# Local attention: turned weights loaded and values moving, outputs scaled after the product and turned back by PE

### What is the reference?

```python
def local_attention(q, k, v):           # 8 heads of 64, windows of 64 tokens
    ...
    bk, bv = (look_around(bk), look_around(bv))      # own window and the one before: 128 keys
    sim = jnp.einsum('bhwid,bhwjd->bhwij', bq, bk)
    mask = (i < j) | (i > j + WINDOW) | (j == -1)
    sim = jnp.where(mask, -jnp.finfo(sim.dtype).max, sim)
    attn = jax.nn.softmax(sim, axis=-1)
    out = jnp.einsum('bhwij,bhwjd->bhwid', attn, bv)
...
def _layer(x, wqkv, qs, ksc, wo, lg, lb, w1, b1, w2, b2):
    ...
    q = l2norm(q) * qs
    k = l2norm(k) * ksc
    q, k = rotary_xpos(q, k)
    o = local_attention(q, k, v)
    x = x + o @ wo
    ...                                  # layer norm, up, gelu gate, down
```

### Which lines change?

The weights are turned as they come from exp, not multiplied by 1/sum; GpSimd's multiplication is gone. In the value products the operands change places: the turned weights are loaded and the values move, so outputs come out by tokens. VectorE multiplies them by 1/sum as it reads them from bank 2 (128x512, into the first half of the tile's own weights), TensorE turns that in four 128x128 blocks into bank 0, and ScalarE's take_o reads there. 1/sum is taken in three small instructions, which put the heads in the order of the outputs. Since bank 0 is also the bank of the q projection, k is projected ahead of q, and q waits for take_o. On ScalarE the fourth aside piece of a slot moves ahead of take_o; on TensorE the turn stands behind the fourth aside piece. The hunk that declares the new signals (o_norm, o_turned; p_norm is dropped) is left out.

```diff
--- before.py
+++ after.py
@@ -562,14 +562,14 @@
                     cols = h_s[:, i * P:(i + 1) * P]
                     if i:
                         pe.wait_ge(rotated.sem, rotated.at(li, i))
+                    mm(ps[:, 1, :], cols, wk, start=True, stop=True).then_inc(qk_tile.sem, 1)
+                    if i >= 3:
+                        pe.wait_ge(o_sb.sem, o_sb.at(li, i - 2))
                     mm(ps[:, 0, :], cols, wq, start=True, stop=True).then_inc(qk_tile.sem, 1)
-                    mm(ps[:, 1, :], cols, wk, start=True, stop=True).then_inc(qk_tile.sem, 1)
 
                 def turn_qk(i):
 
                     pe.wait_ge(v_sb2.sem, v_sb2.at(li, i + 1))
-                    if i >= 2:
-                        pe.wait_ge(o_sb.sem, o_sb.at(li, i - 1))
                     pe.wait_ge(rot_done.sem, rot_done.at(li, i + 1))
                     for kind, bank in enumerate((5, 2)):
                         for hp in range(PAIRS):
@@ -592,7 +592,7 @@
 
                 def turn_p(i):
 
-                    pe.wait_ge(p_norm.sem, p_norm.at(li, i + 1))
+                    pe.wait_ge(p_sb.sem, p_sb.at(li, i + 1))
                     for a, bank in enumerate((2, 5)):
                         if a:
                             pe.wait_ge(v_sb2.sem, v_sb2.at(li, min(i + 3, NT)))
@@ -607,10 +607,18 @@
                     pe.wait_ge(pt_sb.sem, pt_sb.at(li, 2 * i + 2))
                     for hp in range(PAIRS):
                         for a, e, u in ((0, 0, 0), (0, 1, 1), (1, 1, 0), (1, 0, 1)):
-                            last = mm(ps[e * DH:(e + 1) * DH, 2, hp * P + u * DH:hp * P + (u + 1) * DH],
-                                      v_win[:, i, 2 * hp + e, :] if u else v_shift[:, shift_slot(i), 2 * hp + e, :],
-                                      p_turned[:, a, hp * P + u * DH:hp * P + (u + 1) * DH], start=True, stop=True)
+                            last = mm(ps[u * DH:(u + 1) * DH, 2, (2 * hp + e) * DH:(2 * hp + e + 1) * DH],
+                                      p_turned[:, a, hp * P + u * DH:hp * P + (u + 1) * DH],
+                                      v_win[:, i, 2 * hp + e, :] if u else v_shift[:, shift_slot(i), 2 * hp + e, :], start=True, stop=True)
                     last.then_inc(o_ps.sem, 1)
+
+                def turn_o(i):
+
+                    pe.wait_ge(rotated.sem, rotated.at(li, min(i + 3, NT)))
+                    pe.wait_ge(o_norm.sem, o_norm.at(li, i + 1))
+                    for hp in range(PAIRS):
+                        last = nc.tensor.transpose(ps[:, 0, hp * P:(hp + 1) * P], p_win[:, i % 2, hp * P:(hp + 1) * P], ident)
+                    last.then_inc(o_turned.sem, 1)
 
                 for n in range(SLOTS):
                     if n < NT:
@@ -636,6 +644,8 @@
                     if n >= 2:
                         values(n - 2)
                     next(aside, None)
+                    if n >= 2:
+                        turn_o(n - 2)
                 pe.wait_ge(o_sb.sem, o_sb.at(li, NT))
                 for c in range(2):
                     for hp in range(PAIRS):
@@ -885,9 +895,9 @@
 
             def layer_part(li, l, aside):
                 def square(i):
-                    for kind in range(2):
-                        act.wait_ge(qk_tile.sem, qk_tile.at(li, 2 * i + kind + 1))
-                        if i and kind == 0:
+                    for k, kind in enumerate((1, 0)):
+                        act.wait_ge(qk_tile.sem, qk_tile.at(li, 2 * i + k + 1))
+                        if i and k == 0:
                             act.wait_ge(sq_sum.sem, sq_sum.at(li, i))
                         fn(squares[:, kind * HALF:(kind + 1) * HALF], ps[:, kind, :], ACT.Square).then_inc(sq_sb.sem, 1)
 
@@ -916,8 +926,8 @@
                         fn(p_turned[:, a, :], ps[:, bank, :], ACT.Copy).then_inc(pt_sb.sem, 1)
 
                 def take_o(i):
-                    act.wait_ge(o_ps.sem, o_ps.at(li, i + 1))
-                    fn(ff[:, :, i * P:(i + 1) * P], ps[:, 2, :].rearrange("p (h n) -> p h n", h=PAIRS), ACT.Copy).then_inc(o_sb.sem, 1)
+                    act.wait_ge(o_turned.sem, o_turned.at(li, i + 1))
+                    fn(ff[:, :, i * P:(i + 1) * P], ps[:, 0, :].rearrange("p (h n) -> p h n", h=PAIRS), ACT.Copy).then_inc(o_sb.sem, 1)
 
                 def exps(i):
                     act.wait_ge(s_sub.sem, s_sub.at(li, i + 1))
@@ -939,9 +949,9 @@
                     if n >= 2:
                         take_p(n - 2)
                     next(aside, None)
+                    next(aside, None)
                     if n >= 2:
                         take_o(n - 2)
-                    next(aside, None)
                 next(aside, None)
 
                 act.wait_ge(y_mid.sem, y_mid.at(li, 1))
@@ -1289,7 +1299,17 @@
                     dve.wait_ge(p_sb.sem, p_sb.at(li, i + 1))
                     nc.vector.tensor_reduce(den[:, i % 2, :], by_row(p_win[:, i % 2, :]), axis=AX, op=ALU.add).then_inc(p_sum.sem, 1)
                     dve.wait_ge(p_sum.sem, p_sum.at(li, i + 1))
-                    nc.vector.reciprocal(rden[:, i % 2, :], den[:, i % 2, :]).then_inc(p_den.sem, 1)
+                    by_weight, by_head = den[:, i % 2, :].rearrange("p (a h) -> p a h", a=2), rden[:, i % 2, :].rearrange("p (h e) -> p e h", e=2)
+                    nc.vector.reciprocal(by_head[0:DH, :, :], by_weight[0:DH, :, :])
+                    for a in range(2):
+                        last = nc.vector.reciprocal(by_head[DH:P, 1 - a, :], by_weight[DH:P, a, :])
+                    last.then_inc(p_den.sem, 1)
+
+                def outputs(i):
+                    dve.wait_ge(p_den.sem, p_den.at(li, i + 1))
+                    dve.wait_ge(o_ps.sem, o_ps.at(li, i + 1))
+                    tt(by_row(p_win[:, i % 2, 0:INNER]), by_row(ps[:, 2, :]),
+                       rden[:, i % 2, :].rearrange("p (h u) -> p h u", u=1).broadcast_to((P, HEADS, DH)), ALU.mult).then_inc(o_norm.sem, 1)
 
                 for n in range(SLOTS):
                     if n >= 2:
@@ -1302,6 +1322,8 @@
                     if 1 <= n <= NT:
                         tops(n - 1)
                     next(aside, None)
+                    if n >= 2:
+                        outputs(n - 2)
                     next(aside, None)
                 next(aside, None)
                 dve.wait_ge(wo_half.sem, wo_half.at(li, 1))
@@ -1383,11 +1405,6 @@
                 def each(a, n):
                     return a.rearrange("p (h u) -> p h u", u=1).broadcast_to((P, a.shape[1], n))
 
-                def weights(i):
-                    p = by_head(p_win[:, i % 2, :], P)
-                    pool.wait_ge(p_den.sem, p_den.at(li, i + 1))
-                    add(p, p, each(rden[:, i % 2, :], P), ALU.mult).then_inc(p_norm.sem, 1)
-
                 def rotation(i):
                     pool.wait_ge(rotated.sem, rotated.at(li, i + 1))
                     add(rot[:, i % 2, :], rot[:, i % 2, :], rot_sin, ALU.add).then_inc(rot_sum.sem, 1)
@@ -1397,8 +1414,6 @@
                     add(r, r, each(rn[:, i % 2, :], DH), ALU.mult).then_inc(rot_done.sem, 1)
 
                 for n in range(SLOTS):
-                    if n >= 2:
-                        weights(n - 2)
                     next(aside, None)
                     next(aside, None)
                     if n < NT:
```

More of the change, by code:

```diff
@@ L292, in build @@
         qk_turned, qk_sb = sig("qk_turned", 2 * NT), sig("qk_sb", 2 * NT)
-        s_ps, s_top, s_sub, p_sb, p_sum, p_den, p_norm = (
-            sig("s_ps", NT), sig("s_top", NT), sig("s_sub", NT), sig("p_sb", NT), sig("p_sum", NT), sig("p_den", NT), sig("p_norm", NT))
+        s_ps, s_top, s_sub, p_sb, p_sum, p_den = (
+            sig("s_ps", NT), sig("s_top", NT), sig("s_sub", NT), sig("p_sb", NT), sig("p_sum", NT), sig("p_den", NT))
         pt_ps, pt_sb = sig("pt_ps", 2 * NT), sig("pt_sb", 2 * NT)
-        o_ps, o_sb = sig("o_ps", NT), sig("o_sb", NT)
+        o_ps, o_norm, o_turned, o_sb = sig("o_ps", NT), sig("o_norm", NT), sig("o_turned", NT), sig("o_sb", NT)
         wo_half, wo_ps, y_mid = sig("wo_half"), sig("wo_ps", raised=1), sig("y_mid")
```

### What did one profiled run look like?

How to read it: one execution, slowest core, us unless ns; L and a number is a source line. 1 busy time by engine, 2 the same in 40 slices (tenths; PEclk the granted TensorE clock), 3 DMA queues, 4 the chain that set the end, 5 groups by cost and what they waited for, 6 DMA issues and landing times.

```text
span 3390.5 us, 42783 instructions
## 1 busy us (share of the span) xinstructions
PE 2495.8 (74%) x15888; PEld 1405.7 (41%) x15888; DVE 2032.8 (60%) x3331; ACT 1720.8 (51%) x2879; POOL 885.9 (26%) x452
## 2 busy tenths in 40 slices
PE   4676787776876777866778677786786867868776
PEld 2343343443534434444345343443444434444433
DVE  5457484664837658375583846738457384673564
ACT  4447364463644636356463554635645355553543
POOL 0024050231502315023240323303233032420432
PEclk8788898888988889888899788897888978889898
DMA  1000000000010000100101001010000100001010
GB/s 56 25 10 15 22 21 16 27 15 25 18 32 13 12 26 18 32 13 12 29 15 33 16 9 32 12 32 16 21 20 12 34 15 21 23 9 32 18 38 11
DMA packets 47157, 72.59 MB, mean 21 GB/s; under 512 B 6224, under 2 KB 22992, under 8 KB 46672
## 3 DMA queue, kind: packets, MB, share of 16 engines
q1 hardware_dynamic: 46928, 69.57, 7.9%
HBM read 33.90 MB, written 4.19 MB: 11 GB/s over the span
## 4 chain that ended last, share of the span: by engine, by line
PE 41%; DVE 26%; issue 15%; ACT 14%; POOL 2%; SPq 0%; DMA 0%; DVEq 0%; POOLq 0%; ACTq 0%
PE ps L526 6%; PE ps L669 4%; PE ps L385 4%; ACT big L725 4%; PE ps L642 3%; PE ps L610 3%; ACT L725 3%; PE ps L538 3%; PE ps L600 2%; PE ps L675 2%; DVE work L1266 2%; DVE big L1270 2%; PE ps L565 2%; DVE den L1290 2%; PE ps L566 2%
## 5 line engine op out<-in xcount | busy, mean ns | idle before, releaser
L725 ACT ACTIVATE big<-ps 128x512 f32<-128x512 f32 x896 | 492.0, 596 | 515.1 <-PE ps L600 212.6
L1393 POOL TENSOR_TENSOR work<-work,big 128x1024 f32<-128x1024 f32 x128 | 313.5, 2449 | 1515.2 <-DVE big L1270 1515.2
L1389 POOL TENSOR_TENSOR work<-work,rden 128x1024 f32<-128x1024 f32 x128 | 244.9, 1913 | 819.3 <-DVE rden L1292 819.3
L1290 DVE TENSOR_REDUCE den<-work 128x8 f32<-128x1024 f32 x128 | 155.6, 1216 | 292.7 <-ACT work L725 291.9
L600 PE MATMUL ps<-const,work 128*128 128x128 f32 x1024 | 169.3, 314 | 134.2 <-POOL work L1389 117.5
L1397 POOL TENSOR_TENSOR work<-work,rn 128x1024 f32<-128x1024 f32 x128 | 264.0, 2062 | 10.0
L1275 DVE TENSOR_REDUCE ssq<-big 128x16 f32<-128x1024 f32 x128 | 154.0, 1203 | 165.8 <-ACT big L725 165.8
L610 PE MATMUL ps<-big,v_shift 128*64 128x64 f32 x2048 | 181.4, 253 | 69.7 <-ACT big L725 69.7
L610 PEld LDWEIGHTS ps<-big,v_shift 128*64 128x64 f32 x2048 | 164.7, 166 | 136.3 <-issue 136.3
L385 PE MATMUL ps<-z_c,front_w 128*128 128x512 f32 x256 | 157.0, 723 | 80.5 <-DVE z_c L1178 42.4
L600 PEld LDWEIGHTS ps<-const,work 128*128 128x128 f32 x1024 | 135.8, 161 | 191.3 <-POOL work L1389 127.6
(11 more groups left out here) (215 smaller groups left out, 5310.8 us busy)
## 6 DMA issues: line engine op xcount, KB each, us to landing
v_shift<-v_win SPq DMA_DIRECT2D x240, 128.0 KB, 2.2
mlp_w<-in_mlps SPq DMA_DIRECT2D x16, 533.0 KB, 4.9
layer_w<-in_layers SPq DMA_DIRECT2D x32, 256.0 KB, 3.4
layer_w<-in_layers SPq DMA_DIRECT2D x16, 512.0 KB, 5.0
x_in<-in_x SPq DMA_DIRECT2D x8, 512.0 KB, 4.7
out<-work SPq DMA_DIRECT2D x8, 512.0 KB, 3.7
big<-in_table SPq DMA_DIRECT2D x1, 2048.0 KB, 9.9
front_w<-in_front SPq DMA_DIRECT2D x1, 1408.0 KB, 5.7
```

What stands on the lines that cost most here:

```text
L725: return nc.scalar.activation(out, in_, func, **more)
L1290: nc.vector.tensor_reduce(den[:, i % 2, :], by_row(p_win[:, i % 2, :]), axis=AX, op=ALU.add).then_inc(p_sum.sem, 1)
L1389: add(p, p, each(rden[:, i % 2, :], P), ALU.mult).then_inc(p_norm.sem, 1)
L1393: add(rot[:, i % 2, :], rot[:, i % 2, :], rot_sin, ALU.add).then_inc(rot_sum.sem, 1)
```

### How fast was the old version?

| what | value |
| --- | --- |
| profiled execution | 3392.35 us, span 3390.5 us |
| TensorE matmul busy | 2495.8 us, 74% |
| TensorE weight loads busy (overlap the matmuls) | 1405.7 us, 41% |
| VectorE busy | 2032.8 us, 60% |
| ScalarE busy | 1720.8 us, 51% |
| GpSimd busy | 885.9 us, 26% |
| mean granted TensorE clock | 0.866 |
| chain that ended last | PE 41%, DVE 26%, issue 15%, ACT 14%, POOL 2% |

### What was expected?

TensorE's own order was taken to bound full slots. From 3393 us, plus 21 (last batch's full slots), plus 109 (other full slots), minus 45 (last two slots per layer), came 3478 us, range 3415 to 3540 us.

### Did it help?

Run time went up by 5.9%.

The kernel after took 3592.5 us (median of 4 runs, 3585.62 to 3596.49) against 3392.66 us of the kernel before (4 runs, 3391.96 to 3395.39): ratio 1.0587, 95% interval 1.0569 to 1.0604. That is 200 us slower where 85 us were forecast, and above the range of 3415 to 3540 us.

A forecast was written before the change was run, and what follows sets the result against it.

The forecast's parts named there:

- The direction: Whole kernel: slower by over 0.2% with chance 0.87, within 0.2% 0.04, faster by over 0.2% 0.09.
- new steps in series at the end of each slot: After the last value product: VectorE's multiplication 0.68 us, TensorE's turn 0.6 to 1.0 us, only then the next projection.
- That TensorE's own order bounds a full slot: Last batch's full slots: TensorE's sequence from projection to next projection sets the pipeline, 8.50 us.
- That GpSimd's removal brings nothing in a full slot: Full slots: GpSimd's multiplication ends at 3168.65, before the weights are turned at 3169.00, so dropping it gains nothing.
- That the new step costs 1.5 to 2.0 us in a free slot and 1.3 us beside aside pieces: Slot ends: about 21 us over 12 full slots of the last batch, 109 us over the other 84.
- That ScalarE's moved piece would fill its wait ahead of the copy: ScalarE: the moved aside piece fills some of its 225.4 us wait for the value products, limiting the added cost.
- That the last two slots of a layer give 45 us back: 32 slots, two per layer: GpSimd's removal outweighs the new step, net 60 us at best, 45 us taken.
- The gain: Last two slots: sum and product (1.22 and 1.90 us) leave the exp-to-turn chain; TensorE's 117.5 us of waits lie there.
- The cost: Last two slots of each layer: new step of about 1.8 us in each of 32 slots, 58 us.

### Why was the prediction wrong?

The direction was right, and so was the outline of the mechanism: new steps in series at the end of each slot. The path on which they cost in a full slot was wrong, and the size most of all: 85 us forecast, 200 measured. The main cause of the slowdown: the new chain of value products, multiplication by VectorE, turn by TensorE and copy by ScalarE was put in series ahead of the next tile's exp and the next projection. With all added work kept but the turn and its copy moved one slot later, the kernel took 3401.5 us instead of 3592.5; with only the exp moved ahead of that copy, 3457.7 us.

A slot is one of the ten steps in which a layer takes its eight tiles; a full slot has a projection, scores and value products. In all sequences (batches) but the last, pieces of the next one's first block (aside pieces) are put between. Two of the 16 layers belong to the last batch and have none.

- **That TensorE's own order bounds a full slot** was wrong in the kernel before. In the last batch the slot of 8.49 us is a loop of VectorE and ScalarE: sum of the weights to the end of the subtraction 7.27 us, exp 1.08, 0.14 between. The turn mattered less as a delay of the projection than through ScalarE's order, where the next exp stands behind the copy of the outputs: exp began 1.90 us after its input was ready, 0.14 to 1.0 us before the change. Added over 128 tiles, by the start times in the traces, the time from the subtraction's end to exp went from 303.8 to 512.7 us, and to 175.6 us with exp first.
- **That GpSimd's removal brings nothing in a full slot** was right: without the multiplication and with nothing else changed, the time from first to eighth projection was 1563.0 us against 1561.1.
- **That the new step costs 1.5 to 2.0 us in a free slot and 1.3 us beside aside pieces** was right in size: 8.9 to 10.65 us in the last batch, +1.76; and 97.0 us more over the seven intervals between projections of the other 14 layers, which hold five full slots each, so 1.39 us per full slot. The number was in part luck: it was added up along TensorE's order, while the 1.76 us are 1.36 of later exp and 0.40 of more work on VectorE. With exp moved out of the way, the order that the forecast priced left 1.0 us (a slot of 9.94 us against 8.9 before).
- **That ScalarE's moved piece would fill its wait ahead of the copy** came true and was worth nothing. With swap and new order alone that wait fell to 96.7 us, from 223.2 without them, and the kernel took 3352.6 us against 3348.5. In the changed kernel the copy waits for two more steps, and the wait grew to 405.4 us, from 225.4 before.
- **That the last two slots of a layer give 45 us back** is the step that failed most. From the eighth projection to the product with wo, which follows the last slot, the time rose by 80.4 us over the 16 layers; it holds one full slot and those two. At 1.76 us in two layers and 1.39 in 14 the full slot explains 23 us, so by this estimate the two last ones lost about 57 us: some 100 of the 115 us by which the forecast fell short. In the last batch they did give back: the stretch fell by 1.7 us in its two layers though the full slot cost 3.5, so 2.6 us per layer, near the 2.8 that were forecast. In the 14 layers beside aside pieces it rose by 82.1 us, 4.5 us per layer more than the full slot explains. Both terms were mis-sized there:
  - The gain. Removing GpSimd's step was priced at 58 + 45 = 103 us, from 117.5 us of waits taken to be in those 32 slots. Nine waits in the last slot are 97.4 us of it, seven of them 12.45 us long, in the second layer of each of seven batches; those seven are long because the subtraction that feeds exp, and after exp the sum, stood behind aside pieces in VectorE's order. With the multiplication alone left out TensorE still waited 6.96 us there, now for exp: the waits of this instruction fell from 134.3 to 81.5 us, the stretch by 47 us and the kernel by 43.
  - The cost. The new steps cost 693.2 - 565.9 = 127 us in the stretch, 2.65 us per slot; with the full slot's 23 us taken off, about 3.3 us in each of the 32 last slots instead of 1.8. Exp of the last tile stands behind the copy, the copy behind the turn, and the turn behind VectorE's multiplication, which itself stands behind aside pieces (TensorE idle 10.23 us in one slot): in the second layers of those seven batches that exp began 7.2 us after its input was ready, 0.2 us in the kernel before. With exp ahead of the copy the stretch took 593.7 us, so 99.5 of the 127 us were gone; with the multiplication ahead of one aside piece the whole kernel took 3559.4 us, 33 us less.

The Trainium skill, Perfetto Trace Analysis, section "Optimization Strategy", advises to find the gaps of the engine in question, to see which instruction ends them, and to make that dependency start sooner. The traces here agree: GpSimd's 244 us of busy time could be dropped for 43 us, while moving exp up by one place in ScalarE's order was worth 135 us. The Trainium skill, Perfetto Trace Analysis, section "Identifying the Most-Contended Engine", ranks Vector, Scalar and GpSimd by occupancy; here that ranking does not price the change, since VectorE had 103 us more to do at 3592.5 us and, within 5 us of busy time, as much at 3401.5 us.

What stays open: with the turn one slot later the kernel still takes 3401.5 us, where 3348.5 was reached with GpSimd's multiplication left out and none of the new steps, and moving VectorE's multiplication ahead of one aside piece as well did not recover it (3400.9 us). The changed kernel also made the q projection wait for the copy out of a bank they share; the later turn took that wait away together with the turn's place, and the two were not separated. The kernel before, too, holds exp behind the copy of the outputs (303.8 us of lateness in all, part of it behind other pieces of ScalarE); moving exp first there was not tried, so how much of the 135 us is undone loss and how much a gain that the kernel before could have had is not separated.

### What carries over to other kernels?

Where an engine takes up the same loop each slot, write the loop down from the timeline (end of one step, start of the next, over all engines) before pricing a new step, and look what stands behind the new step in every engine's order, not only in the one that does the work. A copy that waits for a new chain holds back whatever follows it in its engine; put the work that is ready first ahead of it, or take the result one slot later. The sum of a wait over a trace is not what its removal brings: here 117.5 us of waits were worth 43 us. Look in which slots it lies, and what would end the wait next. A saving read from slots without pieces put between (2.6 us per layer here) need not hold where other work stands in the queues.

### What was not expected of the hardware?

The same turn of four 128x128 blocks took 0.63 us after 1.31 us of idle time and 1.08 us after 10.23 us. The windows of the kernel after show the granted clock beside it (window, length, then busy time and count of PE, PEld, DVE, ACT, POOL, then the granted clock, DMA share, GB/s):

```profile
1866.00:1871.00 5.00, 0.00 (x0) 0.00 (x0) 4.79 (x8) 3.62 (x6) 0.00 (x0) 0.86 0.00 0
1871.00:1875.00 4.00, 0.00 (x0) 0.00 (x0) 3.83 (x7) 0.00 (x0) 0.00 (x0) 0.50 0.00 0
1875.80:1876.90 1.10, 1.07 (x4) 0.71 (x4) 0.00 (x0) 0.00 (x0) 0.00 (x0) 0.50 0.00 0
...
3507.00:3507.70 0.70, 0.64 (x5) 0.67 (x6) 0.00 (x0) 0.00 (x0) 0.70 (x1) 1.00 0.00 0
```

TensorE did nothing from 1866 on, the clock fell from 1.00 to 0.50 (2.4 to 1.2 GHz) within that stretch, and the turn that ended the wait ran at 0.50. Here the new wait thus cost 0.45 us more than its own length. The same shows in the kernel before, where the turn of eight blocks took 1.97 us after 12.45 us of idle time, at a granted clock of 0.50, and 1.10 us in a full slot. Over the whole profiled execution the mean granted clock went from 0.866 to 0.851.
